# Identity products in PE's waits, and the clearings after block 1 divided among ACT, GpSimd and the prologue

## The edit

`keep_warm(count, bank, n)` issues matrix products of the identity with itself, of four times n columns (512 with the default), into a PSUM bank that nobody reads at that time; PE issues it at eight places. The clearing of HAT after block 1 is divided: POOL clears the first half, ACT the second in three parts (it multiplies by 0.0), the second part ahead of its last `values`. POOL clears XNB before HAT. YR is cleared in the prologue and no more after block 1.

```diff
--- before.py
+++ after.py
@@ -233,6 +233,7 @@
         gn_var = sem("gn_var")
         gn_std = sem("gn_std")
         gn_done = sem("gn_done")
+        half_zero = sem("half_zero")
         map_biased, yr_zero, sum_zero = sem("map_biased"), sem("yr_zero"), sem("sum_zero")
         gn_scale, copy_dve, copy_act = sem("gn_scale"), sem("copy_dve"), sem("copy_act")
         ft0_zero = sem("ft0_zero")
@@ -354,6 +355,8 @@
                                     ALU.add).then_inc(up_ready, 1)
             nc.gpsimd.memset(XPARTS[:, :, B * HW:PXPAD], 0.0).then_inc(xp_pad, 1)
             nc.gpsimd.memset(YACC[:, :], 0.0).then_inc(S0["y_zero"], 1)
+            pool.wait_ge(scaled_ready, 1)
+            nc.gpsimd.memset(YR[:, :], 0.0).then_inc(yr_zero, 1)
             nc.gpsimd.memset(XR[:, :, 0:H + 2:H + 1, :], 0.0).then_inc(border_zero, 1)
             nc.gpsimd.memset(XR[:, :, 1:H + 1, 0:W:W - 1], 0.0).then_inc(border_zero, 1)
 
@@ -469,11 +472,10 @@
 
             row_hats()
 
-            nc.gpsimd.memset(HAT[:, 1:], 0.0).then_inc(hat_zero, 1)
             nc.gpsimd.memset(XNB, 0.0).then_inc(xnb_zero, 1)
+            nc.gpsimd.memset(HAT[:, 1:FILL_COLS], 0.0).then_inc(hat_zero, 1)
             nc.gpsimd.memset(FC[:, 0:R_PAD, :, :], 0.0)
             nc.gpsimd.memset(FC[:, R_PAD + H:R_ROWS, :, :], 0.0).then_inc(fc_zero, 1)
-            nc.gpsimd.memset(YR[:, :], 0.0).then_inc(yr_zero, 1)
             pool.wait_ge(ld_w1, 192)
             row_sums(S1)
             row_sums(S3)
@@ -585,7 +587,14 @@
                             values(event0 + step * STEP + 1)
                             absolute(1 - u, nfill, used, (7, 8))
                             column_hat(1 - u, nfill, GROUPS[3])
-                    values(event0 + TILES)
+
+                    act.wait_ge(S0["z_ready"], done0 + (TILES * 6 + SEED))
+                    third = FILL_COLS // 3
+                    for k in range(3):
+                        part = HAT[:, FILL_COLS + k * third:FILL_COLS + (k + 1) * third]
+                        nc.scalar.activation(part, part, ACT.Copy, scale=0.0).then_inc(half_zero, 1)
+                        if k == 1:
+                            values(event0 + TILES)
 
 
             act.wait_ge(ld_fs, 16)
@@ -683,6 +692,7 @@
                 act.wait_ge(s["px_turned"], SEED + 1)
                 absolute()
                 act.wait_ge(hat_zero, 2)
+                act.wait_ge(half_zero, 3)
                 act.wait_ge(s["abs_done"], SEED + 1)
                 weighted_row(1)
                 block(0, 0)
@@ -1157,6 +1167,12 @@
 
         @block.tensor
         def _(pe):
+            def keep_warm(count, bank, n=PT):
+
+                for _ in range(count):
+                    nc.tensor.matmul(bank[:, 0:4 * n].rearrange("p (r m) -> p r m", r=4), IDENT[:, :],
+                                     IDENT[:, 0:n].unsqueeze(1).to_broadcast([P, 4, n]), start=True, stop=True)
+
             def columns():
 
                 s = S0
@@ -1189,6 +1205,8 @@
                 def distances(parity, fill, px0, chunks, fresh=False):
 
                     for k in chunks:
+                        if fresh and k >= 2:
+                            keep_warm(1, T_BANK, 32)
                         c, m = CHUNKS[k]
                         m0 = fill * nchunk + k
                         if not (fresh and k < 2):
@@ -1264,7 +1282,10 @@
                                         if k == K - 1:
                                             transposes(event, val00 + tile * 2, 1 - t)
                                     contract(event, t)
+                    pe.wait_ge(s["abs_done"], SEED + (fill0 + STEPS + 1) * nchunk)
+                    keep_warm(3, D_BANK[0])
                     transposes(event0 + TILES, val00 + TILES * 2, 1)
+                    keep_warm(1, D_BANK[0], 64)
                     contract(event0 + TILES, 0)
 
                 pe.wait_ge(s["y_done"], y_end)
@@ -1276,9 +1297,12 @@
                         ins = nc.tensor.transpose(D_BANK[j][:, k * PT:(k + 1) * PT],
                                                   YACC[:, first * C:(first + B) * C], IDENT[:, :])
                     ins.then_inc(s["res_mm"], 1)
+                keep_warm(3, T_BANK)
 
             def conv(n, done):
 
+                pe.wait_ge(gn_var, n + 2)
+                keep_warm(3, T_BANK)
                 for j in range(2):
                     pe.wait_ge(copy_dve, 2 * n + j + 1)
                     pe.wait_ge(copy_act, 2 * n + j + 1)
@@ -1397,6 +1422,7 @@
             flag(s, Z_BANK[0])
             feat_arm(1)
             flag_everywhere(s, Z_BANK[0])
+            keep_warm(1, Z_BANK[3])
             pe.wait_ge(xt_act, 4)
             pe.wait_ge(xt_dve, 4)
             pe.wait_ge(xp_pad, 1)
```

## The computation

```python
x = x + _L0_conv_ref(_gn(x), ...)   # deformable, 8 groups x 9 taps, offsets and masks from a 1x1 convolution
x = x + _L1_conv_ref(_gn(x), ...)   # offsets and mask by a 3x3 convolution, 9 bilinear samples per pixel, weighted sum
x = x + _L2_conv_ref(_gn(x), ...)   # 3x3 convolution of the tiles of 32x32 with any value over 1e-6
x = x + _L3_conv_ref(_gn(x), ...)   # as block 2, without a mask
return x
```

## Where the time went without the edit

| what | value |
|---|---|
| median of 3 runs | 526.12 us (525.15 to 526.14) |
| the profiled execution, its time and its span | 525.8 us, 524.0 us |
| PE busy, share of the span | 447.1 us, 85% |
| DVE busy | 445.9 us, 85% |
| ACT busy | 407.0 us, 78% |
| POOL busy | 271.6 us, 52% |
| mean clock granted to PE | 0.941 of full speed |
| chain that ended last, largest shares | PE 67%, DVE 15%, issue 9% |

### One profiled run, no edit

The page is one execution under the profiler, slowest core; times in us unless marked ns, Lnnn a source line. Parts: engine busy times, 40 slices in busy tenths (PEclk is TensorE's granted clock), DMA queues, the critical chain, the costliest instruction groups (busy, mean ns, idle before and its releaser), DMA issues.

```text
span 524.0 us, 11541 instructions
## 1 busy us (share of the span) xinstructions
PE 447.1 (85%) x3371; PEld 399.1 (76%) x3371; DVE 445.9 (85%) x719; ACT 407.0 (78%) x546; POOL 271.6 (52%) x191
## 2 busy tenths in 40 slices
PE   1695999999999999999993588999973379999993
PEld 0682899999999999999992156999970026899993
DVE  4897588999998889889996865999999877599997
ACT  5586899999999999999994597787756278787770
POOL 6144665666666666666669100667770000267773
PEclk9997899999999999999997599999995769999998
DMA  4500000000000000000000000000000000000001
GB/s 138 122 3 1 1 2 1 0 0 0 0 0 0 0 0 0 0 0 0 0 0 0 1 0 1 2 0 0 1 0 0 0 2 1 1 1 0 1 0 41
DMA packets 3504, 4.17 MB, mean 8 GB/s; under 512 B 1769, under 2 KB 2732, under 8 KB 3482
## 3 DMA queue, kind: packets, MB, share of 16 engines
q1 hardware_dynamic: 2956, 3.41, 2.4%
q10 hardware_dynamic: 528, 0.52, 0.3%
HBM read 2.36 MB, written 0.52 MB: 6 GB/s over the span
## 4 chain that ended last, share of the span: by engine, by line
PE 67%; DVE 15%; issue 9%; ACT 5%; POOL 2%; DMA 1%; DVEq 1%; POOLq 0%; ACTq 0%
PE PB L1215 29%; PE PB L1321 14%; PE PB L1199 6%; PE PB L1303 5%; PE PB L1230 4%; PE PB L1287 4%; DVE XR L763 3%; PE PB L1222 3%; DVE ROWH L1032 2%; PE PB L1385 1%; DVE ROWD L968 1%; ACT RELMSK L679 1%; DVE PROD L1032 1%; DVE BST L740 1%; PE PB L1168 1%
## 5 line engine op out<-in xcount | busy, mean ns | idle before, releaser
L1215 PE MATMUL PB<-ARENA,HAT 128*128 x1152 | 181.5, 300 | 0.3 <-issue 0.3
L1215 PEld LDWEIGHTS PB<-ARENA,HAT 128*128 128x128 f32 x1152 | 161.5, 190 | 3.1 <-issue 0.9
L816 DVE TENSOR_TENSOR PROD<-PB,ROWH 128x480 f32<-128x480 f32 x192 | 117.8, 652 | 22.9 <-PE PB L1215 19.8
L1321 PE MATMUL PB<-ARENA,HAT 128*128 x1152 | 130.8, 276 | 2.7 <-ACT ARENA L669 2.5
L1321 PEld LDWEIGHTS PB<-ARENA,HAT 128*128 128x128 f32 x1152 | 129.4, 192 | 4.7 <-issue 4.1
L662 ACT ACTIVATE HAT<-ROWH,PCONST 32x1152 f32<-32x1152 f32 x72 | 90.2, 1252 | 10.3 <-PE PB L1321 9.4
L522 ACT ACTIVATE HAT<-PB 128x512 f32<-128x512 f32 x153 | 85.4, 598 | 12.3 <-PE PB L1199 11.7
L397 POOL TENSOR_TENSOR PROD<-PROD 128x720 f32<-128x720 f32 x32 | 53.7, 1678 | 59.4 <-DVE PROD L816 59.4
L530 ACT ACTIVATE HAT<-HAT,PCONST 128x1024 f32<-128x1024 f32 x66 | 82.9, 1256 | 0.5
L828 DVE TENSOR_REDUCE VAL<-PROD 128x144 f32<-128x1440 f32 x64 | 78.8, 1273 | 4.8 <-DVE PROD L816 1.5
L1199 PE MATMUL PB<-ARENA,SELB 110*128 (+1 forms) x306 | 60.1, 280 | 5.0 <-ACT HAT L522 2.9
(11 more groups left out here) (153 smaller groups left out, 599.6 us busy)
## 6 DMA issues: line engine op xcount, KB each, us to landing
X<-in_x SPq DMA_DIRECT2D x1, 512.0 KB, 4.0
ARENA<-PROD SPq DMA_DIRECT2D x4, 128.0 KB, 2.9
out<-RES SPq DMA_DIRECT2D x1, 512.0 KB, 2.6
ROWD<-in_selb SPq DMA_DIRECT2D x1, 495.0 KB
TOGEN<-in_togen SPq DMA_DIRECT2D x1, 288.0 KB
WR<-in_wr SPq DMA_DIRECT2D x2, 144.0 KB, 2.3
ARENA<-RES ACTq DMA_DIRECT2D x2, 128.0 KB, 3.2
ARENA<-RES SPq DMA_DIRECT2D x2, 128.0 KB, 3.5
```

The lines of the kernel that those rows point to most:

```text
L816: ins = nc.vector.tensor_tensor(prod.rearrange("p (m r w) -> p m r w", m=nb, w=w), z.rearrange("p (m r w) -> p m r w", m=nb, w=w), rowh.un ...
L1215: ins = nc.tensor.matmul(o, lhs, rhs, start=True, stop=True)
L1321: ins = nc.tensor.matmul(Z_BANK[j * 2 + k][:, (t - a) * R_COLS:(t - a + 1) * R_COLS].rearrange("p (y o) -> p y o", y=R_WIN), HATR[:, parit ...
```

## Forecast, written ahead of the run

The prediction took the change of stage as the bound, with PE idle and convolutions starting at half clock. Block 2 -5.6, block 3 -0.4, last block -2.3, loop start -0.8, prologue +0.9 sum to -8.2: 518.0 us, between 515.5 and 521.5.

## On the chip

Change in run time: -0.74%.

| what | before | after |
|---|---|---|
| median | 525.57 us (524.99 to 526.14, 12 runs) | 521.68 us (519.09 to 523.97, 12 runs) |
| ratio after to before | | 0.9926, 95% interval 0.9906 to 0.9947 |
| the profiled execution, its time and its span | 525.8 us, 524.0 us | 523.02 us, 521.2 us |
| mean clock granted to PE | 0.941 | 0.959 |
| PE busy | 447.1 us | 469.3 us |

The kernel is 3.9 us faster by the medians; 8.2 us had been summed up. The times after fall into two groups of six, 519.09 to 520.42 us with a mean granted clock of 0.966 to 0.971, and 522.94 to 523.97 us with 0.959; the median lies between them, where no execution was, and the profiled execution is one of the second group.

What follows compares the result with a forecast made beforehand.

Steps and rivals of the forecast that it cites:

- PE stays busy up to the copies, so its clock should hold: Block 2, convolution's first half: identity products keep PE's clock up until the copies, so it runs at full clock, -2.7 us.
- Clearings, -2.3 us: Block 2: GpSimd's clearings end before VectorE's shifted copies start, which then take 8.96 us instead of 11.33, -2.3 us.
- Reductions at the end of block 1, -0.7 us: End of block 1: PE's transposes before block 2's convolution gain from the clock that holds, -0.7 us.
- The second half of block 2's convolution, +0.1 us: Block 2: the convolution's second half now waits for the copies, so terms -2.3, -2.7 and -0.7 give -5.6 us together.
- Block 3, -0.4 us: Block 3: products at 0.50 only bring the clock's rise forward; the tile maximum ends at 409.04 regardless, so -0.4 us.
- Last block, -2.3 us: Last block: the clock's rise comes near the convolution's start, -2.3 us.
- Start of block 1's loop, -0.8 us: Start of block 1's loop: the first products run at full clock, -0.8 us.
- Prologue, +0.9 us: Prologue: the YR clearing lands beside VectorE's already stretched 128x128 cast, whose next copies release PE, +0.9 us.
- The way to the slower side, near 529 us: Four places: clock falls in gaps, product groups delay transposes and convolutions 1 to 2 us each; near 529 us, slower 0.03.

## Looking back

### Why the prediction was wrong in size and right in direction

It forecast 518.0 us between 515.5 and 521.5; 521.68 was measured, 3.9 us faster instead of 8.2. The main cause of the gain that did come is two parts. The divided clearings alone give 524.00 us, ratio 0.9977: VectorE's shifted copies in block 2 no longer wait for GpSimd and take 8.95 us instead of 11.33. The identity products alone give 523.71 us, ratio 0.9958, by the prologue (1.2 us) and the reductions at the end of block 1 (0.7 us). The main cause of the missing part is that the clock did not hold through the gaps that the products leave: in the profiled executions block 2 brought 3.2 us where 5.6 had been forecast, and the last block nothing where 2.3 had been. With these gaps filled too the kernel took 518.07 us.

**The failed step: "PE stays busy up to the copies, so its clock should hold".** The prediction counted the first half of block 2's convolution at full clock, -2.7 us. But that half waits for the end of the first half of VectorE's copies, not for their start: they begin at 286.40 us and release it at 291.04. Three products of 512 columns take 2.81 us, and 2.32 us of idle time are left before it. The clock fell to 0.50 at 290.8 us, and the first half took 5.39 us, as before (5.38). With five products there it took 2.78 us, and the kernel 519.98 us. The prediction has no term for this idle time. How long the clock outlives PE's last product differs in the traces. Here it was 2.1 us. In the kernel before it was 3.7 us at the end of block 2 (PE stopped at 389.8 us and the clock fell at 393.5), and with the products alone 4.0 us at this very place. The Trainium skill says in "TensorE: Matmul & The Clock Gate", section "What's actually happening", that the hardware looks at PE's activity in a rhythm of its own, which doesn't start anew with a kernel. The traces fit that and don't show it.

**Clearings, -2.3 us: right.** The profiled copies went from 11.33 to 8.95 us, and the stage from the group norm to block 2's second half of offsets (ACT's copy of the convolution's second half out of PSUM) from 17.38 to 15.00 us with the clearings alone. In the kernel before, the first of the 16 copies took 2.85 us and ended at 290.26, when GpSimd's last clearing had ended at 289.96; its neighbours took 0.56 each. Two copies from its chain and the last clearing from its timeline:

```profile
287.41 2.85 DVE XR L763
...
290.27 0.56 DVE XR L763
...
289.01 0.95 POOL L476 MEMSET YR<- 128x1024 f32 x1
```

The Trainium skill states in "SBUF — State Buffer", section "SBUF: two separate sides", that VectorE and GpSimd have a port pair in common which one of them locks for a whole instruction. The trace agrees in that one copy is stretched by 2.3 us and none is slowed by a share. But the copy waited through the rest of one clearing and the three behind it.

**Reductions at the end of block 1, -0.7 us: right** (9.80 to 9.13 us). The products under VectorE's last sums kept the clock at 1.00, where it had fallen at 280.9 us before. With the clearings alone the stage takes 9.84 us, so the products bring it. ACT's part of the clearing fitted in its wait, which had been 3.32 us.

**The second half of block 2's convolution, +0.1 us: too small.** The prediction lets it wait for the copies and takes 0.1 off its three terms for that. Where the gap ahead of the first half is filled, the second half's offsets come 4.37 us after the first's instead of 3.91, so 0.5, and from the end of block 1 up to these offsets 5.3 us are gained, not 5.6.

**Block 3, -0.4 us: not shown.** The measured stages are 20.22 us in the profiled execution of the change, 19.37 before, and 18.99 to 19.01 in the six other traces. One of these six is of the kernel with the clearings alone, which has no products, so the 0.37 us can't be put down to them. The loss of 0.85 us had no term in the prediction: with the first half at full clock PE ends it in 2.78 us and waits 1.58 us for VectorE's second half of the copies, the clock falls again at 403.4 us, and the second half takes 4.48 us. What is won in the first half opens a gap that can lose it in the second; in four other traces with the products it took 2.78 us.

**Last block, -2.3 us: measured 0.05** (108.31 and 108.26 us from its group norm to the end). The first half came down to 2.78 us as forecast, and ACT's first offsets began 8.33 us after the group norm instead of 10.90. The second half then took 4.31 us after its gap, and the next products of that block started at half clock. In four other traces with this gap left the stage took 107.8 to 108.2 us, so it brought 0.5 us at most. Two products in that gap made the second half 2.78 us and the stage up to the second offsets 2.08 us shorter than before, and the whole stage 2.0 us; with both gaps filled the kernel took 518.07 us, ratio 0.9861, the time that had been forecast for the change.

**Start of block 1's loop, -0.8 us: measured nothing.** The clock fell at 51.8 us instead of 45.3 and rose at 58.7 instead of 55.6, so the first products of the loop still ran at 0.50. The loop made up for the later rise and ended as late after the flag, 234.96 us against 234.91; in four other traces with these products it took 234.71 to 234.78. Taking these products out left the time at 521.87 us.

**Prologue, +0.9 us: the term was right, another was missing.** The YR clearing delays block 1's flag by 0.89 us when it stands alone. But the three products ahead of it bring 1.21 us: the first 32 transposes take 4.01 us instead of 5.46. The prediction has no term for them; the clock column, which shows 1.00 there from the start, gives no hint of it. Together it was -0.30. The price of the clearing is not fixed: VectorE's 128x128 cast beside GpSimd took 2.42 us without it, and between 2.60 and 3.32 us in the six traces with it.

**The way to the slower side, near 529 us: in part right in mechanism, not in price.** It had the clock fall in the gaps, which happened, and each group of three products then take twice as long and end after the wait that it should fill. Where they began at half clock they took up to 5.49 us instead of 2.81, but delayed the convolution by 0.2 us at most. At 1 to 2 us for each of four places its own terms add up to 528.7 to 532.7 us, so 529 was their lower end.

**What stays open.** The two groups of executions don't come from one gap. Without the products at the start of block 1's loop, an execution of 520.47 us has a span 2.5 us shorter than the profiled one of the change: 0.87 us of it in block 2's first half, where the clock fell 0.3 us after the start instead of before it, 1.23 us in block 3's second half, and 0.39 us in the last block. With both gaps filled four executions lay between 517.51 and 518.64 us, a spread of 1.1 us instead of 4.9. That speaks for the gaps together as the cause, but they are few executions, and one trace of each kernel. Why the same gap of 1.58 us lets the clock fall in one execution and not in another was not found.

### What to carry to other kernels

Keeping the clock up pays only when the whole wait is filled: count the products against the wait's length, up to the instruction that has to be fast, and look for the next wait that the faster half opens. When a stage begins with VectorE copies between SBUF tensors, let GpSimd finish before them, and price a clearing that is moved at its new place, where it can stretch another copy. A kernel with a clock-dependent wait has to be judged by several executions, as a single profile may be of either kind, and a median may lie where no execution is.

### What the runs showed of the hardware

The clock can fall after a gap of only 1.6 us, and while PE is at work again: in the kernel after, block 3's second half began at 402.57 us and the clock fell at 403.4. Without the products at the start of block 1's loop, the same half began after the same gap of 1.58 us and kept it (2.78 us). From PE's last product to the fall of the clock it took 2.1 to 4.0 us at the start of block 2 in three traces (2.1 in the kernel after, 2.6 without the products at the loop's start, 4.0 with the products alone).

The granted clock column is no evidence at the start of an execution. It shows 1.00 there, but the weight loads of the same identity products start 0.85 us apart in the prologue and 0.43 us apart at the end of block 1. In the kernel after, the prologue:

```profile
13.04 0.34 PEld L1173 LDWEIGHTS PB<-IDENT 128*128 128x128 f32 x1 [0.52 <-issue]
13.89 0.34 PEld L1173 LDWEIGHTS PB<-IDENT 128*128 128x128 f32 x1 [0.52 <-issue]
```

and the end of block 1:

```profile
276.44 0.19 PEld L1173 LDWEIGHTS PB<-IDENT 128*128 128x128 f32 x1 [0.24 <-issue]
276.86 0.19 PEld L1173 LDWEIGHTS PB<-IDENT 128*128 128x128 f32 x1 [0.24 <-issue]
```

So PE starts at its lower level (1.2 of 2.4 GHz), whatever the column says. The three products in the prologue took 4.15 to 5.49 us in the six traces that have them, against 2.82 at the end of block 1, and the 32 transposes behind them 4.01 us, against 5.44 and 5.46 without products.
